# Half of a norm multiply on GpSimd, joined small operations, and separate step orders for the end segments

**Profile.** How to read it: one execution, slowest core, us unless ns; L and a number is a source line. 1 busy time by engine, 2 the same in 40 slices (tenths; PEclk the granted TensorE clock), 3 DMA queues, 4 the chain that set the end, 5 groups by cost and what they waited for, 6 DMA issues and landing times.

```text
span 2491.8 us, 50055 instructions
## 1 busy us (share of the span) xinstructions
PE 1848.2 (74%) x19185; PEld 1124.4 (45%) x19185; DVE 1608.1 (65%) x2723; ACT 1385.3 (56%) x1959; POOL 747.4 (30%) x884
## 2 busy tenths in 40 slices
PE   4637676978788786978788787969688776686555
PEld 3324333644445454545445454535454444343434
DVE  5446557587675967587676857597767853663433
ACT  3516455656566655667465665667475644464332
POOL 1100014143331425142333315142333323333341
PEclk8968778989899898989899898989899887788878
DMA  4000000000000000000000000000000000000000
GB/s 119 1 4 2 1 5 1 2 1 2 11 1 2 1 11 2 2 1 2 10 2 1 1 11 2 2 1 2 10 2 1 2 5 1 1 1 5 1 1 5
DMA packets 20875, 14.77 MB, mean 6 GB/s; under 512 B 6819, under 2 KB 19469, under 8 KB 20621
## 3 DMA queue, kind: packets, MB, share of 16 engines
q1 hardware_dynamic: 20621, 11.32, 1.6%
HBM read 9.21 MB, written 2.10 MB: 5 GB/s over the span
## 4 chain that ended last, share of the span: by engine, by line
PE 45%; DVE 18%; issue 16%; ACT 9%; DVEq 6%; POOLq 3%; ACTq 3%; POOL 1%; DMA 0%; SPq 0%
PE ring L1103 10%; PE ring L1180 6%; DVE neg_max L923 4%; PE ring L1311 4%; ACT fbig L615 4%; PE ring L1165 3%; PE ring L1314 3%; PE ring L1388 3%; PE ring L1154 3%; DVEq L1014 2%; PE ring L1368 2%; PE ring L1269 2%; DVE bbig L1016 2%; PE ring L1352 2%; ACT bbig L615 2%
## 5 line engine op out<-in xcount | busy, mean ns | idle before, releaser
L615 ACT ACTIVATE fbig<-ring 128x1024 f32<-128x1024 f32 (+2 forms) x640 | 687.6, 1118 | 167.1 <-PE ring L1103 66.2
L923 DVE TENSOR_REDUCE neg_max<-ring 128x2 f32<-128x1024 f32 x512 | 609.3, 1218 | 172.0 <-PE ring L1144 114.6
L615 ACT ACTIVATE bbig<-ring 128x1024 f32<-128x1024 f32 x192 | 189.6, 1022 | 211.5 <-PE ring L1103 135.2
L569 POOL TENSOR_TENSOR lrn<-lss,neg_half 128x16 f32<-128x16 f32 x64 | 190.4, 2974 | 380.5 <-DVE lss L1007 365.5
L1154 PE MATMUL ring<-fbig 59*128 59x512 bf16 (+1 forms) x1024 | 210.8, 426 | 79.3 <-ACT fbig L615 57.6
L1180 PE MATMUL ring<-fbig,v_all 128*32 128x256 f32 x4096 | 258.0, 394 | 13.4 <-ACT fbig L615 6.7
L1103 PE MATMUL ring<-ident,bbig 128*128 128x128 f32 x585 | 120.4, 370 | 177.4 <-DVE bbig L1016 157.6
L1165 PE MATMUL ring<-fbig 59*128 59x512 bf16 (+1 forms) x1024 | 203.0, 408 | 59.5 <-ACT lprob L615 32.1
L573 POOL TENSOR_TENSOR bbig<-bbig,rot_s 128x256 f32<-128x256 f32 x256 | 220.4, 891 | 0.0
L615 ACT ACTIVATE lprob<-ring,lneg 128x128 f32<-128x128 f32 x512 | 139.0, 383 | 144.3 <-DVE lneg L1027 130.7
L497 POOL TENSOR_TENSOR rstd<-mv,neg_half 128x4 f32<-128x4 f32 x48 | 48.9, 1019 | 476.2 <-DVE mv L826 476.2
(11 more groups left out here) (163 smaller groups left out, 3479.2 us busy)
## 6 DMA issues: line engine op xcount, KB each, us to landing
x_next<-in_x SPq DMA_DIRECT2D x8, 256.0 KB, 3.3
out<-yb SPq DMA_DIRECT2D x8, 256.0 KB, 2.8
wl_qkv<-in_wl_qkv SPq DMA_DIRECT2D x1, 1536.0 KB
w<-in_w SPq DMA_DIRECT2D x1, 682.0 KB
rot_c<-in_rot_c SPq DMA_DIRECT2D x2, 256.0 KB
rot_s<-in_rot_s SPq DMA_DIRECT2D x2, 256.0 KB
wl_o<-in_wl_o SPq DMA_DIRECT2D x2, 256.0 KB
fbig<-in_alibi_b SPq DMA_DIRECT2D x1, 256.0 KB, 6.1
```

What stands on the lines that cost most here:

```text
L569: G.tensor_tensor(lrn[:, t, :], lss[:, t, :], neg_half[:, 0:16], ALU.pow).then_inc(lrn_ready, 1)
L615: return nc.scalar.activation(dst, src, func, **k)
L923: release(V.tensor_reduce(neg_max[:, g, t, 2 * pr:2 * pr + 2], take(a, "s1", *i)[:].rearrange("p (m s) -> p m s", m=2), op=ALU.max, axis=A ...
```

**Starting point.**

- median of 3 runs: 2495.57 us (2494.83 to 2498.28)
- the profiled execution, its own time: 2493.65 us
- its span in the profile: 2491.8 us
- TensorE matmuls busy: 1848.2 us (74%)
- VectorE busy: 1608.1 us (65%)
- ScalarE busy: 1385.3 us (56%)
- GpSimd busy: 747.4 us (30%)
- chain that ended last, by engine: PE 45%, DVE 18%, issue 16%, ACT 9%, DVEq 6%, POOLq 3%, ACTq 3%
- mean granted TensorE clock: 0.870 of full speed

**Reference program.**

```python
x = _layernorm(x + _L0_attn_ref(x, ...), axis=-1)
x = _layernorm(x + _L0_ffn_ref(x, ...), axis=-1)
x = _layernorm(x + _L1_attn_ref(x, ...), axis=-1)
x = _layernorm(x + _L1_ffn_ref(x, ...), axis=-1)

# in each of the two layers of _L1_ffn_ref (8 heads of 64, window 64):
q, k = l2norm(q) * qs, l2norm(k) * ksc        # l2norm: t / max(norm(t), 1e-12)
q = q * cos * scale + rotate_half(q) * sin * scale
k = k * cos / scale + rotate_half(k) * sin / scale
o = local_attention(q, k, v)
x = x + o @ wo
h = layernorm(shift_token(x)) * lg + lb
a, g = split(h @ w1 + b1)
x = x + (a * gelu(g)) @ w2 + b2
```

**Change tried.** The multiply of a tile's rotated queries and keys by their inverse norms is split: VectorE does the queries' half, GpSimd the keys' half, in its program at the `ro` step; the transposes and the next user of the buffers wait for both. The two products with `rot_c` on VectorE become one, as do the two reciprocals and the two multiplies behind `pv`; the four products with `rot_s` on GpSimd become two. In `LAST`, VectorE does one of these two. `ORDER` and `LAST_ORDER` are changed, and `SECOND` and `NEXT` get orders of their own.

```diff
@@ -57,10 +57,15 @@
 
 FIRST_ORDER = ("0000000000000000000000000050000500000050000000000005005000000000000000000000000000000000000000000011"
          "11111111111111")
-ORDER = ("0002000220000000020002020000203020000200200003000232020030003002000030000000003002300030003000300003"
-         "0000433000300030000404000400444014000400212200000001200011200200101102032000201020320320100000002003"
-         "000330200003020033000310003010034003300000300130000000401400040001041000044004004404")
-LAST_ORDER = ("2222222222323323233232333334333344444444222222232222332233233233333433334444444444")
+ORDER = ("0002000220000000200020000020203000020000000000020020003200000030200220300003033002300030303000304300"
+         "0300000330000040004400004000440014004000212200000002100010102010112002030000200010202000032132020330"
+         "032300030000002000030310004031003100330000003013000000400410004000040100044004004404")
+SECOND_ORDER = ("0000000000000000000000000000000000000000000000000000000000000000000000000000000000000000000000100000"
+         "1000000001000110101000000000000010000000001000000000001000000000000000000000000010000100100010010010"
+         "00")
+NEXT_ORDER = ("2020022002223220220003322033203320333030034033003000340444444040020022000002000022023222320322333020"
+         "300020300003033000000304030300000300000300000000040000040000040000404440444")
+LAST_ORDER = ("2222222322232322333322333334333344444444222222232223232233233233333433334444444444")
 
 
 LOCAL_FRONT = [("qk", 0), ("qk", 1), ("ro", 0), ("rT", 0), ("v", 0), ("qk", 2), ("ro", 1), ("rT", 1), ("qk", 3), ("ro", 2), ("rT", 2),
@@ -123,11 +128,7 @@
     for d in digits:
         order.append(next(left[int(d)]))
     assert len(order) == sum(len(s) for s in streams)
-    return [(step[0], step[2]) for step in order if step is not None]
-
-
-def absent(steps):
-    return [None] * len(steps)
+    return [(step[0], step[2]) for step in order]
 
 
 class Segment:
@@ -208,16 +209,19 @@
         ring = [ctx.enter_context(nc.psum_tensor(f"ring{i}", [P, 1024], F32)) for i in range(RING)]
         ATT, FFN = [attention_steps(a) for a in range(2)], ffn_steps()
         BACK = [head_steps(), local_steps(), foot_steps()]
-        NO_BACK = [absent(s) for s in BACK]
         WEIGHTS = weight_steps()
         FIRST = Segment(interleaved([ATT[0], FFN, [], [], [], WEIGHTS], FIRST_ORDER), [1] + [0] * (RING - 1) + [1])
-        SECOND = Segment(interleaved([ATT[0] + ATT[1], FFN] + NO_BACK, ORDER), FIRST.after(1))
+        SECOND = Segment(interleaved([ATT[0] + ATT[1], FFN], SECOND_ORDER), FIRST.after(1))
         BOTH = Segment(interleaved([ATT[0] + ATT[1], FFN] + BACK, ORDER), SECOND.after(1))
-        NEXT = Segment(interleaved([absent(ATT[0]) + ATT[1], absent(FFN)] + BACK, ORDER), BOTH.after(seqs - 2))
+        NEXT = Segment(interleaved([ATT[1], []] + BACK, NEXT_ORDER), BOTH.after(seqs - 2))
         LAST = Segment(interleaved([[], []] + BACK, LAST_ORDER), NEXT.after(1))
 
         place = BOTH.order.index
         assert place(("l", 0, "xT")) < place((1, "xT")) and place((0, "norm")) < place((1, "xT")) < place(("f", "q1", 0))
+        place = SECOND.order.index
+        assert place((0, "norm")) < place((1, "xT")) < place(("f", "q1", 0))
+        place = NEXT.order.index
+        assert place(("l", 0, "xT")) < place((1, "xT"))
 
 
         ident = sb("ident", [P, P])
@@ -352,6 +356,7 @@
         lrn_ready = sem("lrn_ready")
         lsin_ready = sem("lsin_ready")
         lrot_ready = sem("lrot_ready")
+        lsum_ready = sem("lsum_ready")
         lvb_ready = sem("lvb_ready")
         lneg_ready = sem("lneg_ready")
         h_back = sem("h_back")
@@ -561,6 +566,13 @@
                 G.tensor_tensor(xb[:], x[:], zeros[:, 0:T].unsqueeze(2).broadcast_to([P, T, D]), ALU.add)
                 pool.drain().then_inc(xb_ready, 1)
                 for l, (kind, t) in ((l, i) for l in range(LAYERS) for i in LOCAL_FRONT):
+                    if kind == "ro":
+                        yield ("l", l, "ro", t)
+                        pool.wait_ge(lsum_ready, n * 8 + l * 4 + t + 1)
+                        keys = lrs[:, t % 2, 1]
+                        G.tensor_tensor(keys, keys, lrn[:, t, LH:2 * LH].unsqueeze(2).broadcast_to([P, LH, LD]),
+                                        ALU.mult).then_inc(lrot_ready, 1)
+                        continue
                     if kind != "qk":
                         continue
                     yield ("l", l, "qk", t)
@@ -568,13 +580,10 @@
                     pool.wait_ge(lss_ready, n * 8 + l * 4 + t + 1)
                     G.tensor_tensor(lrn[:, t, :], lss[:, t, :], neg_half[:, 0:16], ALU.pow).then_inc(lrn_ready, 1)
 
-                    for half in range(2):
-                        for side in range(2):
-                            G.tensor_tensor(
-                                lsq[:, t % 2, side, :, 32 * half:32 * half + 32],
-                                lqk[:, t % 2, side, :, 32 - 32 * half:64 - 32 * half],
-                                rot_s[:, l, t, side, 32 * half:32 * half + 32].unsqueeze(1).broadcast_to([P, LH, 32]),
-                                ALU.mult)
+                    for half in range(1 if seg is LAST else 0, 2):
+                        to, of = slice(32 * half, 32 * half + 32), slice(32 - 32 * half, 64 - 32 * half)
+                        G.tensor_tensor(lsq[:, t % 2, :, :, to], lqk[:, t % 2, :, :, of],
+                                        rot_s[:, l, t, :, to].unsqueeze(2).broadcast_to([P, 2, LH, 32]), ALU.mult)
                     pool.drain().then_inc(lsin_ready, 1)
 
             def local(seg, turn, n):
@@ -724,7 +733,7 @@
                         src = take(*L, "qk", t)[:]
                         if t >= 2:
 
-                            act.wait_ge(lrot_ready, n * 8 + l * 4 + t - 1)
+                            act.wait_ge(lrot_ready, 2 * (n * 8 + l * 4 + t - 1))
                         copy(lqk[:, t % 2].rearrange("p s h d -> p (s h d)"), src)
                         release(copy(lsq[:, t % 2].rearrange("p s h d -> p (s h d)"), src, ACT.Square), *L, "qk", t)
                         act.drain().then_inc(lraw_ready, 1)
@@ -1000,20 +1009,25 @@
 
                         dve.wait_ge(lraw_ready, n * 8 + l * 4 + t + 1)
                         V.tensor_reduce(lss[:, t, :], lsq[:, t % 2].rearrange("p s h d -> p (s h) d"), op=ALU.add, axis=AX)
-                        for side in range(2):
-                            V.tensor_tensor(lrs[:, t % 2, side], lqk[:, t % 2, side],
-                                            rot_c[:, l, t, side, :].unsqueeze(1).broadcast_to([P, LH, LD]), ALU.mult)
+                        V.tensor_tensor(lrs[:, t % 2], lqk[:, t % 2], rot_c[:, l, t].unsqueeze(2).broadcast_to([P, 2, LH, LD]), ALU.mult)
                         dve.drain()
                         V.tensor_scalar(lss[:, t, :], lss[:, t, :], 1e-24, None, ALU.max).then_inc(lss_ready, 1)
+                        if seg is LAST:
+                            dve.drain()
+                            to, of = slice(0, 32), slice(32, 64)
+                            V.tensor_tensor(lsq[:, t % 2, :, :, to], lqk[:, t % 2, :, :, of],
+                                            rot_s[:, l, t, :, to].unsqueeze(2).broadcast_to([P, 2, LH, 32]), ALU.mult)
+                            dve.drain()
                     elif kind == "ro":
                         yield (*L, "ro", t)
                         flat = lambda v: v[:, t % 2].rearrange("p s h d -> p (s h d)")
                         heads = lrs[:, t % 2].rearrange("p s h d -> p (s h) d")
                         dve.wait_ge(lsin_ready, n * 8 + l * 4 + t + 1)
                         V.tensor_tensor(flat(lrs), flat(lrs), flat(lsq), ALU.add)
-                        dve.drain()
+                        dve.drain().then_inc(lsum_ready, 1)
                         dve.wait_ge(lrn_ready, n * 8 + l * 4 + t + 1)
-                        V.tensor_tensor(heads, heads, lrn[:, t, :].unsqueeze(2).broadcast_to([P, 16, LD]), ALU.mult).then_inc(lrot_ready, 1)
+                        V.tensor_tensor(heads[:, 0:LH], heads[:, 0:LH], lrn[:, t, 0:LH].unsqueeze(2).broadcast_to([P, LH, LD]),
+                                        ALU.mult).then_inc(lrot_ready, 1)
 
             def local_layer(seg, turn, n, l):
                 take, release = taking(seg, turn)
@@ -1027,14 +1041,12 @@
                         V.tensor_reduce(lneg[:, t, :], o[:].rearrange("p (h k) -> p h k", k=P), op=ALU.max, axis=AX,
                                         negate=True).then_inc(lneg_ready, 1)
                     else:
-                        for m in range(2):
-                            o4 = o[:, 512 * m:512 * m + 4 * (LD + 1)].rearrange("p (h d) -> p h d", d=LD + 1)
-                            V.reciprocal(lrsum[:, 4 * m:4 * m + 4], o4[:, :, LD])
+                        o4 = o[:].rearrange("p (m c) -> p m c", m=2)[:, :, 0:4 * (LD + 1)].rearrange("p m (h d) -> p m h d", d=LD + 1)
```

(10 more changed lines are left out.)

**Outcome.** Slower: a run takes 5.5% more time than it did.

The change made the kernel slower. It takes 2632.2 us (2629.9 to 2635.7, 4 runs) against 2495.2 us beside it: 1.055 times as long, 95% interval 1.0532 to 1.0568, or 137 us. The forecast was 2475 us, 2445 to 2502.

The account below looks back on a forecast made before the run. No single engine was taken to bound the kernel: a turn is held by TensorE and by waits on the others in program order. Terms: -12 - 10 - 4 + 6 = -20 us, giving 2475 us, range 2445 to 2502.

Parts of the forecast that it names:

- The new order leaves room for that: Steady turns: the new order absorbs the later keys and the engines' mutual slowing; gain 2 us per turn, 12 us in six.
- 3 us net a layer in the last segment: Last segment: keys' multiply behind the next tile's power and half rotation comes 3 us later per layer, net of joined operations.
- the way to the other side: Seven turns: late keys' multiply delays each tile's transposes 4 us, over 100 us, all but 35 hidden: 2510 us; slower 0.17.
- The turns were put at 279 us each: From 380 to 2052 us: six steady turns of 279 us, TensorE busy 1341.8 of 1672 us.
- VectorE was to give up 8 us a turn: Steady turns: half the norms multiply, joined products and reciprocals save VectorE about 1 us per tile, eight tiles a turn.
- both engines slow each other: Steady turns: GpSimd's added multiply slows both GpSimd and VectorE while they overlap; no separate size given.
- The segment behind the turns was to gain 10 us by its own order: Segment from 2052 to 2276 us, 224 us: spreading the second attention over both local layers saves about 10 us.
- The second segment was to gain 4 us: Second segment: given a gain of 4 us.
- The last segment was to lose 6 us: Last segment, a chain of 216 us: keys 3 us later per layer, so 6 us lost.
- The joined operations were counted as a gain: Steady turns: joined product and reciprocals count within about 1 us per tile; last segment: joined half rotation takes about 1.4 us off.

**Why the prediction was wrong.**

The forecast was 2475 us, 20 us faster; measured were 2632.2, 137 us slower.

The main cause is the place of the keys' multiply in GpSimd's program. It stands behind the next tile's power (2.9 us) and rotation (2.5 to 3 us, half of that in the last segment), and in some tiles behind the filling of `lvb`, while TensorE waits for it: 235.1 us in all, against 157.6 us for VectorE's multiply before and 112.5 us with that multiply under the new orders. With the same multiply, still on GpSimd, moved ahead of the next tile's power, the kernel took 2529.2 us, 103 us less. With it back on VectorE it took 2530.3 us. With it cut to one head of eight at its late place it still took 2605.0 us, so that of these 102 us about 27 go to its work and its overlap with VectorE at that place and about 75 to the place alone. At the early place the whole multiply on GpSimd, its overlap with VectorE included, costs nothing against VectorE doing it.

The second cause is the joined operations, about 41 us: with the keys on VectorE and the step orders of before, the kernel took 2535.0 us against 2494.2. By segments of the profiled executions, in us (the first column is the time to the first local block, the last the whole span):

| | before the first local block | six steady turns | last but one segment | last segment | span |
|---|---|---|---|---|---|
| joined operations and half rotation, old orders | +0.5 | +36.5 | -2.2 | +6.6 | +41.4 |
| new orders, keys' multiply still on VectorE | -7.5 | +12.2 | -6.3 | -5.3 | -6.9 |
| keys' multiply to GpSimd, new orders | -2.3 | +51.8 | +38.0 | +15.9 | +103.4 |
| the whole change | -9.3 | +100.6 | +29.4 | +17.2 | +137.8 |

Point by point:

- *"The new order leaves room for that"*, so that six steady turns gain 12 us: this is the step that failed. The turns lost 100.6 us, 52 of them by the late keys, 37 by the joined operations and 12 by the new order itself. With the old orders the changed kernel took 2684.7 us, 150 more than with the keys on VectorE; with the new orders the keys cost 102. So the order leaves room for about 48 us of 150. The prediction saw the mechanism, priced it once at 3 us net a layer in the last segment and again, as the way to the other side, at over 100 us before hiding, and then took the hidden case with no row that showed it. Of that rival the sizes were off: it let the orders hide all but 35 us where 102 were left, and it counted eight late tiles in a turn where six are late.
- The turns were put at 279 us each. They are 276.0, since the border of the next segment was read 15.5 us too late.
- VectorE was to give up 8 us a turn. It gave up 2.6 (199.5 to 196.9 us busy in a turn). The queries' half took 1.34 us and not 0.70, because it mostly ran beside an instruction of GpSimd. The prediction said that both engines slow each other and put no number on it.
- The segment behind the turns was to gain 10 us by its own order, from a base of 224 us; by the right border the base is 239.7. It lost 29.4. The order gained 6.3 us there and the joined operations 2.2, and the late keys took 38.
- The second segment was to gain 4 us; 9.3 were gained up to the first local block.
- The last segment was to lose 6 us and lost 17.2. The chain was read rightly, the keys behind the next power and half rotation, but it was sized too low: the late keys cost 15.9 us there. The joined operations with the half rotation, counted as a gain, cost 6.6 more, and the new order gave 5.3 back.
- The joined operations were counted as a gain. With GpSimd's two joined products back to four the kernel took 2514.5 us instead of 2535.0, so about 20 of their 41 us are due to those. There is no sign of more work in them, as the two take 2.47 us alone, against 2.77 us for four. A longer GpSimd instruction holds up VectorE's multiply longer, 2.14 against 1.59 us, and TensorE, 0.5 us later, stays on half clock and takes 3.32 instead of 2.06 us for the next product.

What stays open is the other 20 us of the joined operations. The kernel that has only VectorE's joined operations and its half rotation took 2514.5 us, and these weren't taken apart. All that the traces show is that in the turns TensorE's matmuls took 21 us longer and its idle time fell by 5 us. Each row of the table was measured on top of the ones above it, and another sequence gives other sizes: the late keys cost 150 us with the old orders and 102 with the new ones, and the 41 and the 20 us were measured with the old ones alone.

**What to carry to other kernels.**

When work moves to an engine with time to spare, read what stands ahead of it in that engine's program, not its busy share: GpSimd was idle 70% of the time, and still a multiply of 1.04 us started 3.0 to 6.0 us late in three tiles of four, behind work that is needed only after it. First write the short operation that others wait for, then the long one that runs ahead; that move alone was worth 103 us. And where VectorE and GpSimd work beside each other on SBUF operands, one long GpSimd instruction may cost more than two short ones: here it cost 20 us.

**What the runs showed of the hardware.**

VectorE's two-operand multiply and GpSimd's products take turns by whole instructions. Single, GpSimd's four products take 2.77 us together and VectorE's multiply of queries and keys 1.24 us where neither is held up; where they met, GpSimd's group took 4.02 us, and 2.77 + 1.24 is 4.01. Joined, the two products take 2.47 us without VectorE's multiply beside them, and 3.74 us with it, and 2.47 + 1.24 is 3.71. VectorE waited for the rest of the product that was running, so a product twice as long made its multiply 0.55 us longer. The Trainium skill, "SBUF — State Buffer", section "Who interferes with whom", has it so: "A DVE instruction with two SBUF inputs contends with a GpSimd instruction that reads SBUF". Of the ports that the two share the section says that "it's an exclusive lock", and these sums agree.

A wait of half a microsecond was followed by a loss larger than itself. The transposes that waited 0.74 instead of 0.20 us stood behind a stretch in which TensorE had idled 4.4 us and its clock had gone to 0.50, which is 1.2 of 2.4 GHz. The clock came back later, and the four matmuls behind took 3.32 instead of 2.06 us. That the wait held the clock back is read from the order of events in two kernels, the same in five turns of each; it was not tried by itself. The Trainium skill, "TensorE: Matmul & The Clock Gate", section "Part 1: The HAM clock gate (the "warmup" mystery)", puts it as "the default state is throttled, and activity releases the throttle"; the trace agrees, with a granted clock of 0.50 behind the idle 4.4 us and of 0.73 in the second stretch of 4 us, in which TensorE was busy throughout.
